# Row tiles of an expert stage in a ring of four, normalised rows on ScalarE, and a residual split by columns

**Profiler page.** One profiled execution on the slowest core, in us unless ns is written; L12 is line 12 of the kernel. 1 busy time (PEld: TensorE's weight loads), 2 busy tenths in 40 slices (PEclk: granted clock), 3 DMA queues, 4 the chain that ended last, 5 costly groups with the idle time before them and its releaser, 6 DMA issues. The chain is left out here.

```text
span 1112.0 us, 16916 instructions
## 1 busy us (share of the span) xinstructions
PE 996.2 (90%) x4989; PEld 840.1 (76%) x4989; DVE 788.3 (71%) x1690; ACT 528.2 (48%) x1199; POOL 484.0 (44%) x468
## 2 busy tenths in 40 slices
PE   3774658678999999999999999999999999999986
PEld 2664446557888888788888887888888888888875
DVE  6774444977777778587878676787878786877634
ACT  2554445235545454444555453545455455445522
POOL 3721112745544355253535443544545354533303
PEclk9897888789999999999999999999999999999998
DMA  8315656421010010101000110110011000001022
GB/s 304 114 38 173 228 198 233 153 73 39 23 37 29 11 38 29 32 2 47 29 20 20 31 37 13 39 30 19 11 48 30 20 20 29 18 3 39 10 85 76
DMA packets 36504, 67.51 MB, mean 61 GB/s; under 512 B 4380, under 2 KB 5416, under 8 KB 36408
## 3 DMA queue, kind: packets, MB, share of 16 engines
q1 hardware_dynamic: 32400, 57.90, 16.0%
q0 software_dynamic: 1280, 4.20, 1.2%
q10 hardware_dynamic: 2728, 4.24, 1.0%
HBM read 52.16 MB, written 14.16 MB: 60 GB/s over the span
## 5 line engine op out<-in xcount | busy, mean ns | idle before, releaser
L1128 POOL TENSOR_TENSOR ropes<-ropes 128x512 f32<-128x512 f32 x80 | 104.4, 1305 | 232.7 <-DVE ropes L1288 232.7
L1203 ACT ACTIVATE pr<-PS,nmax 128x384 f32<-128x384 f32 x256 | 146.5, 579 | 123.0 <-DVE nmax L1303 122.8
L1215 ACT ACTIVATE pT_hi<-PS 128x512 fp32r<-128x512 f32 x192 | 107.2, 594 | 161.1 <-PE PS L1438 161.1
L1324 DVE TENSOR_TENSOR pT_lo<-PS,pT_hi 128x512 fp32r<-128x512 f32 x192 | 126.8, 688 | 56.2 <-ACT pT_hi L1215 54.8
L65 PE MATMUL PS<-xT_hi,wp_hi 128*128 128x512 f32 x384 | 151.2, 394 | 6.7 <-DVE ropes L1288 5.3
L67 PE MATMUL PS<-xT_hi,wp_lo 128*128 128x512 f32 x384 | 151.9, 395 | 0.0
L66 PE MATMUL PS<-xT_lo,wp_hi 128*128 128x512 f32 x384 | 151.6, 395 | 0.0
L1288 DVE TENSOR_TENSOR ropes<-PS,sin 64x512 f32<-64x512 f32 x160 | 110.2, 689 | 5.0
L1438 PE MATMUL PS<-ident,pr 128*128 128x128 f32 x768 | 106.2, 274 | 6.4 <-issue 5.3
L1438 PEld LDWEIGHTS PS<-ident,pr 128*128 128x128 f32 x768 | 88.7, 140 | 29.4 <-issue 18.0
L65 PE MATMUL PS<-wo_hi,oT_hi 128*128 128x512 f32 x256 | 105.7, 413 | 0.0
(11 more groups left out here) (250 smaller groups left out, 2230.5 us busy)
## 6 DMA issues: line engine op xcount, KB each, us to landing
raw<-in_attn_w SPq DMA_DIRECT2D x80, 256.0 KB, 2.7
raw<-in_expert_w SPq DMA_DIRECT2D x32, 256.0 KB, 4.7
x<-in_expert_w SPq DMA_DIRECT2D x28, 256.0 KB, 4.7
x<-in_x SPq DMA_DIRECT2D x16, 256.0 KB, 4.3
x_slots<-y ACTq DMA_DIRECT2D x1, 3840.0 KB, 12.8
y<-x_slots SPq DMA_DIRECT2D x15, 256.0 KB, 5.0
expert_out<-y SPq DMA_DIRECT2D x15, 256.0 KB, 2.0
x_spill<-x SPq DMA_DIRECT2D x8, 256.0 KB, 3.1
```

Of the source, the lines that this page charges most:

```text
L1128: pool.tensor_tensor(full[m % 2][:, :], full[m % 2][:, :], rot[m % 2][:, :], ALU.add).then_inc(roped, 1)
L1203: act.activation(pr[par][:, h, :], PS[:, SC[h], 0:WIN], ACT.Exp, bias=nmax[par][:, h:h + 1], scale=-1.0, accum_out=rsum[par][:, h:h + 1]). ...
L1215: act.activation(pT[0][:, c, :], PS[:, bank, :], ACT.Copy).then_inc(pT_hi, 1)
L1324: dve.tensor_tensor(pT[1][:, c, :], PS[:, bank, :], f32(pT[0][:, c, :]), ALU.subtract).then_inc(pT_lo, 1)
```

**Starting point.**

- time, median of 3: 1112.28 us (1109.69 to 1114.26)
- profiled execution: time, span: 1113.79 us, 1112.0 us
- busy share of the span: PE, DVE, ACT, POOL: 90%, 71%, 48%, 44%
- GB/s moved in the first 8 of 40 slices: 304 114 38 173 228 198 233 153
- granted PE clock in the first 8 slices, tenths: 9 8 9 7 8 8 8 7
- PE busy in the first 8 slices, tenths: 3 7 7 4 6 5 8 6

**Task.**

```python
xn = _layernorm(x)                      # (2, 512, 512)
Q, K, V = xh * q_bind, xh * k_bind, xh * v_bind          # 4 heads of 128
attn = jnp.where(causal, sigmoid(scores * 4.0), 0.0)
s = einsum('bhts,bshd->bthd', attn, V)
selected = argmax(softmax(xn @ gate_w.T + gate_b))       # one of 8 experts per token
g = silu(xn @ expert_w[selected].T + expert_b[selected])
x = x + s * g
xn = _layernorm(x)
...                                     # layer 1
```

**Modification.**

- The expert stage's row tiles go to a ring of four buffers in `xn[:, 0:4]`, and the first four are asked for before weight tile 4, once the scatter and the low halves of V of the first batch are done.
- The normalised rows of both norms are made on ScalarE as `x * rs + mb`, with `mb = -mean * rs` one more small VectorE operation; before, VectorE made them, and GpSimd those of the second half of the first norm. The casts of the bias table and of `tri` go to ScalarE too.
- GpSimd issues the gathers before the splits of layer 1's first two weights, which now come after the residual.
- The residual of the second batch is split at column 256: the half of the heads done early is added by GpSimd before the last heads end, the rest afterwards by GpSimd (two tiles) and VectorE (two tiles). VectorE takes the low halves of the second norm after both halves' scales.

```diff
+READY = (EARLY - H0) * P
@@ class Norm
-        dve.sem_inc(self.rs_ready, 1)
+        dve.scalar_tensor_tensor(out=self.mb[:, h], in0=self.mv[:, h, 0], scalar=-1.0, in1=rs,
+                                 op0=ALU.mult, op1=ALU.mult).then_inc(self.rs_ready, 1)
-    def rows(self, eng, half):
+    def rows(self, act, half):
+        act.wait_ge(self.rs_ready, half + 1)
         for t in range(TB * half, TB * (half + 1)):
-            eng.tensor_scalar(self.xn[:, t, :], self.src[:, t, :], self.mv[:, t, 0:1], self.rs[:, t:t + 1],
-                              ALU.subtract, ALU.mult).then_inc(self.xn_ready, 1)
+            act.activation(self.xn[:, t, :], self.src[:, t, :], ACT.Identity, bias=self.mb[:, t:t + 1],
+                           scale=self.rs[:, t:t + 1]).then_inc(self.xn_ready, 1)
@@ block_a, sync
-        xg = [y[:, TB + 2 + i, :] for i in range(2)]
+        xg = [xn[:, i, :] for i in range(TB)]
             def load_rows(j):
-                if j >= 2:
-                    sp.wait_ge(xg_turned, j - 1)
-                sp.dma_start(xg[j % 2], ...).then_inc(xg_in[j % 2], 16)
+                if j >= TB:
+                    sp.wait_ge(xg_turned, j - TB + 1)
+                sp.dma_start(xg[j % TB], ...).then_inc(xg_in[j % TB], 16)
             load_weights(3)
-            load_weights(4)
             sp.wait_ge(scattered, 16 * NT)
-            load_rows(0)
-            load_rows(1)
+            sp.wait_ge(xv_lo, TB)
+            for j in range(TB):
+                load_rows(j)
             sp.wait_ge(tile_ready, 1)
             for j in range(SLOT_TILES):
-                if j >= 1 and j + RING < SLOT_TILES:
+                if j + RING < SLOT_TILES:
                     load_weights(j + RING)
-                if j + 2 < SLOT_TILES:
-                    load_rows(j + 2)
+                if j + TB < SLOT_TILES:
+                    load_rows(j + TB)
@@ gpsimd
-            pool.wait_ge(norm0.rs_ready, 2)
-            norm0.rows(pool, 1)
...
-            (splits of kept.wp, then query_rows, then the gathers)
+            (query_rows, then the gathers)
+            pool.wait_ge(s_done, EARLY)
+            for t in range(TB, NT):
+                pool.wait_ge(yg_in[t], 16)
+                pool.tensor_tensor(y[:, t, 0:READY], y[:, t, 0:READY], xn[:, t, 0:READY], ALU.mult).then_inc(scaled, 1)
+                pool.wait_ge(scaled, t - TB + 1)
+                pool.wait_ge(x_in[t], 32)
+                pool.tensor_tensor(x[:, t, 0:READY], x[:, t, 0:READY], y[:, t, 0:READY], ALU.add).then_inc(x1_pool, 1)
+            pool.wait_ge(s_done, NH)
+            (the same of columns READY: for tiles TB + 2 and TB + 3)
+            (splits of kept.wp)
@@ scalar
                 norm0.deviations(act, half)
+                norm0.rows(act, half)
...
+            act.wait_ge(late_in, 16 * len(late))
+            act.wait_ge(eb_blank, 1)
+            for at in (0, LO_AT):
+                act.activation(ebs[at:at + E0, :], eb[at:at + E0, :], ACT.Copy).then_inc(eb_hi, 1)
+            act.activation(tri_b[:, :], tri[:, :], ACT.Copy).then_inc(eb_hi, 1)
             value_high(0)
...
                 norm1.deviations(act, half)
+                norm1.rows(act, half)
@@ vector, second norm
-            norm1.rows(dve, 0)
-            norm1.statistics(dve, step, 1, lambda t: dve.wait_ge(x1_pool, t - TB + 1), first_lows)
+            dve.wait_ge(s_done, NH)
+            for t in range(TB, TB + 2):
+                finish_late(t)
+            norm1.statistics(dve, step, 1, lambda t: dve.wait_ge(*late_ready(t)))
             norm1.scales(dve, step, 1)
-            norm1.rows(dve, 1)
-            for t in range(TB, NT):
+            for t in range(NT):
                 norm1.low(dve, t)
```

More of the change, by code:

```diff
@@ L167, in __init__ @@
         self.src, self.xn, self.xT, self.PS, self.ident = src, xn, xT, PS, ident
-        self.st, self.mv, self.ve, self.sd, self.rs, self.tmp = scratch
+        self.st, self.mv, self.ve, self.sd, self.rs, self.tmp, self.mb = scratch
         self.var_ready = sem(f"{name}_var_ready")
@@ L248, in block_a @@
         mv = sb(ctx, "mv", [P, NT, 2])
-        ve, sd, rs, tmp8 = (sb(ctx, n, [P, NT]) for n in ("ve", "sd", "rs", "tmp8"))
-        scratch = (st, mv, ve, sd, rs, tmp8)
+        ve, sd, rs, tmp8, mb = (sb(ctx, n, [P, NT]) for n in ("ve", "sd", "rs", "tmp8", "mb"))
+        scratch = (st, mv, ve, sd, rs, tmp8, mb)
         bv = sb(ctx, "bv", [3 * H0, P])
@@ L298, in block_a @@
         s_rows = [s0[:, :, :], xn[:, TB:, :]]
-        x_in = [sem(f"x_in{t}") for t in range(NT)]
+        x_in = kept.x_in = [sem(f"x_in{t}") for t in range(NT)]
         early_in, late_in = sem("early_in"), sem("late_in")
@@ L305, in block_a @@
         bind_rows, bind_turned, bind_ready, eb_ready = (sem(n) for n in ("bind_rows", "bind_turned", "bind_ready", "eb_ready"))
+        eb_hi, eb_blank = sem("eb_hi"), sem("eb_blank")
         xv_hi, xv_lo = sem("xv_hi"), sem("xv_lo")
@@ L315, in block_a @@
         prepared, blanked, scattered = sem("prepared"), sem("blanked"), sem("scattered")
-        xg_in = [sem(f"xg_in{i}") for i in range(2)]
+        xg_in = [sem(f"xg_in{i}") for i in range(TB)]
         xg_turned, xgT_hi, xgT_lo = sem("xg_turned"), sem("xgT_hi"), sem("xgT_lo")
@@ L322, in block_a @@
         scaled = sem("scaled")
-        x1_ready, x1_pool = sem("x1_ready"), sem("x1_pool")
+        x1_ready, x1_late = sem("x1_ready"), sem("x1_late")
+        x1_pool = sem("x1_pool")
         norm0 = Norm(sem, "norm0", x, xn, xT, PS, ident, scratch)
@@ L351, in xf_of, with late_ready @@
             return xf[n % TB] if n < EARLY else xf[2 + (n - EARLY) % 2]
+        def late_ready(t):
+            return (x1_late, t - TB + 1) if t < TB + 2 else (x1_pool, t - 1)
         def col0(j):
@@ L374, in load_rows @@
             def load_rows(j):
-                if j >= 2:
-                    sp.wait_ge(xg_turned, j - 1)
-                sp.dma_start(xg[j % 2], x_slots.rearrange("(j p) d -> j p d", p=P)[j]).then_inc(xg_in[j % 2], 16)
+                if j >= TB:
+                    sp.wait_ge(xg_turned, j - TB + 1)
+                sp.dma_start(xg[j % TB], x_slots.rearrange("(j p) d -> j p d", p=P)[j]).then_inc(xg_in[j % TB], 16)
             def store_products(j):
@@ L418, in _ @@
             for t in range(NT):
-                sp.wait_ge(*((x1_ready, t + 1) if t < TB else (x1_pool, t - TB + 1)))
+                sp.wait_ge(*((x1_ready, t + 1) if t < TB else late_ready(t)))
                 sp.dma_start(x1_rows[t], x[:, t, :]).then_inc(x1_stored, 16)
@@ L434, in query_rows @@
                 elif n >= EARLY:
-                    pool.wait_ge(xg_turned, SLOT_TILES - (n - EARLY) % 2)
-                    if n >= EARLY + 2:
-                        pool.wait_ge(q_ready, n - 1)
+                    pool.wait_ge(q_ready, EARLY if n < EARLY + 2 else n - 1)
                 s = slice(b * T, (b + 1) * T)
@@ L470, in _ @@
                 query_rows(n)
[L472 to L475, removed]
             for n in range(EARLY + 2, NH):
@@ L482, in _ @@
             for t in range(NT):
-                if t == TB:
+                if t == TB + 2:
                     pool.wait_ge(q_ready, NH)
@@ L486, in _ @@
                                         ).then_inc(yg_in[t], 16)
-            pool.wait_ge(s_done, NH)
+            pool.wait_ge(s_done, EARLY)
             for t in range(TB, NT):
                 pool.wait_ge(yg_in[t], 16)
-                pool.tensor_tensor(y[:, t, :], y[:, t, :], xn[:, t, :], ALU.mult).then_inc(scaled, 1)
+                pool.tensor_tensor(y[:, t, 0:READY], y[:, t, 0:READY], xn[:, t, 0:READY], ALU.mult).then_inc(scaled, 1)
                 pool.wait_ge(scaled, t - TB + 1)
                 pool.wait_ge(x_in[t], 32)
-                pool.tensor_tensor(x[:, t, :], x[:, t, :], y[:, t, :], ALU.add).then_inc(x1_pool, 1)
+                pool.tensor_tensor(x[:, t, 0:READY], x[:, t, 0:READY], y[:, t, 0:READY], ALU.add).then_inc(x1_pool, 1)
+            pool.wait_ge(s_done, NH)
+            for t in range(TB + 2, NT):
+                pool.tensor_tensor(y[:, t, READY:], y[:, t, READY:], xn[:, t, READY:], ALU.mult).then_inc(scaled, 1)
+                pool.wait_ge(scaled, t - 1)
+                pool.tensor_tensor(x[:, t, READY:], x[:, t, READY:], y[:, t, READY:], ALU.add).then_inc(x1_pool, 1)
+            pool.sem_inc(kept.lo, RAW_SLOTS)
+            for c, (high_half, low_half) in enumerate(kept.wp):
+                pool.wait_ge(kept.hi, c + 1)
+                pool.tensor_tensor(low_half[:, :], kept.raw[:, c, :], f32(high_half[:, :]), ALU.subtract).then_inc(kept.lo, 1)
         @block.scalar
@@ L570, in run_heads @@
                 rows_out(ns[-1])
+            act.wait_ge(late_in, 16 * len(late))
[3 more added lines that the diff above has]
+            act.activation(tri_b[:, :], tri[:, :], ACT.Copy).then_inc(eb_hi, 1)
             value_high(0)
-            act.wait_ge(late_in, 16 * len(late))
             gate_rows(0)
@@ L634, in _ @@
```

(38 more changed lines are left out.)

**Outcome.** Change in run time: -4.4%.

The changed kernel takes 1063.25 us (median of 4 runs, 1062.15 to 1063.96) against 1113.07 us; the ratio is 0.9556, 95% interval 0.9533 to 0.958. The profiled execution took 1063.96 us, its span is 1062.2 us.

What follows compares the result with a forecast made beforehand. It took the expert stage to be held by TensorE's waits for row tiles, with only two buffers behind stores and weights. Gains of 10 + 26 + 4 + 2 = 42 us gave 1070 us, range 1058 to 1090.

Steps and rivals of the forecast that it cites:

- TensorE's first wait for rows, ahead of the stage: Before the expert stage: rows turned right after TensorE's heads, not at 91.11, so the first product starts about 10 us earlier.
- The stage at 4.4 us a tile: Expert stage, 15 tiles: with rows asked for four tiles ahead, 66 us for 92, a gain of 26.
- The transfers were taken near 304 GB/s: Expert stage: 1.57 MB a tile is 5.2 us at that rate, though only 11 tiles still fetch weights then.
- The next limit is ScalarE: Expert stage after the waits go: four weight copies, a row copy and an output, 3.7 us a tile; transfers close behind.
- The front, all up to the end of the early heads: Second half's rows move from GpSimd to ScalarE, whose queue also holds other copies; a gain of 4 us counted.
- The second half's rows on ScalarE: In the front: about 0.6 us for each of four, where GpSimd takes 8.25 us.
- The tail, all after the expert stage: Gathers no longer wait for weight splits; against that, VectorE gets late column halves before first low halves; gain of 2 us.
- VectorE's cast that ran beside a weight split of GpSimd: In the tail: this 3.15 us cast should shrink; no new size given.

**Why the prediction was right, and where a step was not.**

The main cause of the 50 us is the row tiles of the expert stage. Before, with two buffers, a row tile was asked for only after the store of a finished tile and behind 1 MB of weights, and TensorE stood 40.7 us in eight waits for rows. With the ring of four and its order of requests put alone into the kernel before, the kernel took 1070.18 us for 1113.28; with the ring cut back to two buffers in the changed kernel, 1099.43 for 1063.25, and 30.1 us of those waits were back. In the stage itself the order is not what changed: with four buffers, too, a row tile's request stands behind a tile's weights. But the order is a second way to much of the same gain: two buffers with the rows asked for ahead of the weights took 1076.38 us, 23 of the 36 us. The other 13 they could not give, as a row tile asked for first still took 5.0 us from request to turn.

- **TensorE's first wait for rows, ahead of the stage, counted at 10 us: held.** The first rows are asked for at 58.02 us for 86.43, where they stood behind a weight tile whose buffer was not free. From the last turn of the six early heads to the first expert product it was 14.0 us and is 4.9, 9 us less.
- **The stage at 4.4 us a tile, a gain of 26 us: the right mechanism, the size too small.** It takes 57.5 us for 92.4, 3.83 a tile, a gain of 35. Two terms were mis-sized. The transfers were taken near 304 GB/s, the mean of the first slice of the page before; but that slice has stretches without transfers in it, 20 GB/s in its last 3.8 us, and held 392 GB/s for the 16 us ahead of them. In the new stage they ran at 402. And the clock was left out: with the waits gone its granted level in the stage rose from a mean of 0.83 to 1.00, the upper of its two levels, and TensorE's busy time fell from 61.45 to 53.75 us for the same products. A tile right after a wait shows it: before, 4.8 us from the turn at 108.99 to the last product at 113.83, and 3.2 us for the next tile without a wait.
- **"The next limit is ScalarE", at 3.7 us a tile, with the transfers close behind: wrong in its order.** The transfers are the limit. With half the weight bytes left out from tile 4 on, and every copy and product still done, the stage took 53.1 us and the tiles 3.4 to 3.5 us. There ScalarE kept up, with TensorE busy all the time, so TensorE is the limit behind the transfers. ScalarE's 3.7 was the sum of mean durations, and its operations overlap a little at their ends: in that run an output of 0.58 us started at 92.87, and the next operation at 93.34. The measured 402 GB/s fits the Trainium skill, "DMA: Bandwidth & Descriptors", section "Where 436 GB/s comes from", which puts the ceiling of the ports at about 435; the trace stays under it. The same section has transfers between HBM and SBUF bound at about 358 GB/s by the HBM side; the 402 measured here, on one core, lies above that, and the measurement decides.
- **The front, all up to the end of the early heads, counted at 4 us: held, a little more.** The end of the early heads comes 5.7 us earlier. The second half's rows on ScalarE take 2.93 us for GpSimd's 8.25. Of two kernels with the ring and the old tail, the one with the new front reached its first expert product 5.0 us earlier than the one with the old front, and took 6.0 us less (1064.19 and 1070.18).
- **The tail, all after the expert stage, counted as a gain of 2 us: wrong.** VectorE's cast that ran beside a weight split of GpSimd did shrink, from 3.15 to 1.03 us, but the low halves of the last head took 3.34 us for 1.73. And from VectorE's first residual step to the first projection it takes 23.1 us for 20.4, and 20.3 with the old tail put back into the changed kernel. GpSimd's column halves now run beside VectorE's residual, whose steps take 1.1 to 1.2 us for 0.69; in the old tail the same clash fell on the norm's small steps (up to 1.19 us for 0.16) and its rows (3.64 for 1.92). The Trainium skill, "SBUF — State Buffer", section "Who interferes with whom", says that a VectorE instruction with two inputs in SBUF contends with a GpSimd instruction that reads SBUF; the durations of the residual and of the small steps with two inputs agree. The rows, which read one whole tensor, slowed as well. So the change moved the clash rather than removed it, and it put the low halves that the projection waits for behind the second half's scales. In the whole time this doesn't show (1063.25 and 1064.19 us, with overlapping intervals): the loss is read from the traces alone.

The sum came out at 50 us for 42, inside the range, but in part by errors that cancel: the stage gave 9 us more than counted, the front 2 more, the first wait 1 less, the tail 5 less. The other 3 us of the 50 lie in layer 1, which isn't edited: 872.2 us for 875.2. There TensorE's wait for ScalarE's attention rows `pr` is 0.3 us for 2.6. With the ring put alone into the kernel before, layer 1 took 875.5 us with 2.7 us of that wait; in the five profiled kernels with the new front it took 871.7 to 873.7, with 0.3 to 0.4. So those 3 us seem to go with the front and not with the ring. What the front does to that wait was not found, and the executions of one kernel differ by as much.

**What to carry to other kernels.**

When an engine waits for a small transfer, look in the issuing queue at what stands ahead of it: here a wait for a finished tile and 1 MB of weights turned a short load into a round trip that only two tiles shared. More buffers, so that it is asked for more tiles ahead, took the wait away; asking for it ahead of the weights, with the two buffers kept, took away much of it. Then size the stage anew from both what removed waits give back (the clock too) and the rate that the trace shows while transfers run (392 GB/s here), not the mean of a slice with idle time in it (304), because the next limit may be the transfers.

**What the runs showed that had not been expected.**

Transfers of 256 KB with requests far ahead, reads and writes mixed, held 402 GB/s over 16 us on this core, while the median time from request to landing of a row tile rose to 6.2 us (5.0 before) and that of a store to 6.6 us (2.0 before): the stage is faster although each transfer takes longer.
